# Softmax in the transposed layout, with the mask rows transposed by DMA

### Which function is being tuned?

```python
def _L0_gnn_ref(hidden, adj, A_interval, a_rel, t_rel, time_w):
    e_struct = jnp.einsum('bid,bjd,rd->bijr', hidden, hidden, a_rel)
    tenc = jnp.cos(A_interval[..., None] * time_w)      # A_interval is adj
    e_time = jnp.einsum('bijt,rt->bijr', tenc, t_rel)
    e = leaky_relu(e_struct + e_time, negative_slope=0.2)
    idx = jnp.clip(adj - 1, 0, 4)[..., None]
    sel = jnp.take_along_axis(e, idx, axis=-1)[..., 0]
    alpha = jnp.where((adj >= 1) & (adj <= 5), sel, -9e15)
    alpha = softmax(alpha, axis=-1)
    return jnp.einsum('bij,bjd->bid', alpha, hidden)

# x: (16, 1024, 256) float32, adj: (16, 1024, 1024) int32
x = _layernorm(x + _L0_gnn_ref(x, adj, adj, a_rel, t_rel, time_w), axis=-1)
```

### What does the change do?

Each tile's scores are now held transposed: the partitions are the elements that a softmax row sums over, and the rows lie along the free axis, so the exponentials come out as the last product needs its weights. The blocks of a tile are the stored ones below the diagonal and TensorE's transposes of those beside it. The mask rows are made as bf16 and transposed by a DMA from SBUF to SBUF. In place of each row's own extreme, one maximum of the batch is subtracted; it is found from the leaky scores' maxima, one TensorE transpose and two reductions. A column of ones beside x gives the row sums in the last product, which is 258 wide. The leaky ReLU of s + c is made as 0.2 (s + ReLU(4 (s + c))), which is less by 0.2 c everywhere and so leaves the softmax alone. x is loaded a second time for the transposes, two tiles at once, and the scaled x is split from PSUM. The output is stored in half batches. A guard again sends unusual inputs to a general path.

```diff
+LOADED = 16
+PREP = 14
+SCORES = 12
+ROWS_LOADED = 10
+ADJ_LOADED = 8
+SPLIT = 6
+CONVERTED = 5
+TURNED = 4
 ADJ_SLOTS = 4
+BITS_SLOTS = 2
+MASK_SLOTS = 4
...
+    DS = D + 2
...
+            def load_adj(j, loop):
+                until(sp, bits_ready, j - ADJ_SLOTS + 1, loop, PAIR)
+                sp.dma_start(adj_rows[:, j % ADJ_SLOTS, :], adj_tiles[:, at(j, loop, 1), :].rearrange("p a j -> p (a j)")).then_inc(adj_loaded[j % ADJ_SLOTS], 16)
+            def turn_mask(k, loop):
+                until_all(sp, loop, (bits_ready, k + 1, PAIR), (masked_ready, k - MASK_SLOTS + 1, PAIR))
+                sp.wait_ge(ident_ready, 1)
+                sp.dma_start_transpose(maskT[:, k % MASK_SLOTS, :, :], bits[:, k % BITS_SLOTS, :]).then_inc(mask_turned[k % MASK_SLOTS], 16)
...
-            def make_mask(j, loop):
-                until_all(pool, loop, (adj_loaded[j % ADJ_SLOTS], 16 * (j // ADJ_SLOTS + 1), 16 * PAIR // ADJ_SLOTS), (low_ready, j - 1, PAIR))
-                pool.tensor_scalar(mask[:, j % 2, :], adj_rows[:, j % ADJ_SLOTS, :], -1.0, -MASKED, ALU.add, ALU.mult).then_inc(mask_ready, 1)
+            def convert(j, loop):
+                until_all(pool, loop, (adj_loaded[j % ADJ_SLOTS], 16 * (j // ADJ_SLOTS + 1), 16 * PAIR // ADJ_SLOTS),
+                          (mask_turned[(j - BITS_SLOTS) % MASK_SLOTS], 16 * ((j - BITS_SLOTS) // MASK_SLOTS + 1), 16 * PAIR // MASK_SLOTS))
+                pool.tensor_scalar(bits[:, j % BITS_SLOTS, :], adj_rows[:, j % ADJ_SLOTS, :], -1.0, MASKED, ALU.add, ALU.mult).then_inc(bits_ready, 1)
...
-            def split_ax(g, loop):
-                until(pool, ax_hi_ready, g + 1, loop, PAIR)
-                pool.tensor_tensor(ax_lo[:, g % TILES, :, :], ax[:, g % 2, :, :], ax_hi[:, g % TILES, :, :].bitcast(F32),
-                                   ALU.subtract).then_inc(ax_lo_ready, 1)
...
+            def raise_pT(q, loop):
+                until(act, probs_ready, q + 1, loop, PAIR)
+                until(act, o_ready, q - 1, loop, PAIR)
+                act.activation(pT_hi[:, q % 2, :, :], probs[:, q % 2, :, :], ACT.Copy).then_inc(pT_hi_ready, 1)
+            def raise_xT(g, loop):
+                half, c = g // TILES % 2, g % TILES
+                until(act, xT_ready, g // 2 + 1, loop, PAIR // 2)
+                until(act, group_multiplied, (g // TILES - 1) * GROUPS + GROUPS_TO_ROW[c + 1], loop, 2 * GROUPS)
+                act.activation(xT_hi[:, half, :, c * P:(c + 2) * P], ps_x[:].rearrange("p k t i -> p k (t i)"), ACT.Copy)
+                for d in range(DC):
+                    last = act.activation(ax_hi[:, c:c + 2, d, :], ps_x[:, d, :, :], ACT.Copy, scale=a_cols[:, d, 0:1])
+                last.then_inc(ax_hi_ready, 1)
+            def exponentials(q, loop):
+                half = q // TILES % 2
+                until(act, masked_ready, q + 1, loop, PAIR)
+                until(act, neg_max_ready, q // TILES + 1, loop, 2)
+                act.activation(probs[:, q % 2, :, :], probs[:, q % 2, :, :], ACT.Exp, bias=neg_max[:, half:half + 1],
+                               scale=1.0).then_inc(probs_ready, 1)
+            def scale_o(q, loop):
+                until(act, inv_ready, q + 1, loop, PAIR)
+                if q % TILES == 0:
+                    until(act, out_stored[q // TILES % 2], 32 * (q // PAIR), loop, 32)
+                act.activation(y[:, q // TILES % 2, q % TILES, :], ps_o[:, q % 2, 0:D], ACT.Copy,
+                               scale=inv[:, q % PAIR:q % PAIR + 1]).then_inc(o_scaled, 1)
...
+            def steep_scores(s, loop):
+                batch, half = s // TILES, s // TILES % 2
+                for k, (row, column, count) in enumerate(SETS[s % TILES]):
+                    n = batch * GROUPS + GROUPS_BEFORE[s % TILES] + k
                     until(act, group_multiplied, n + 1, loop, 2 * GROUPS)
-                    until(act, group_stored, n - 1, loop, 2 * GROUPS)
-                    act.activation(slope[:, n % 2, 0:width], ps_scores[:, n % 2, 0:width], ACT.Identity,
-                                   bias=neg_c[:, 1:2], scale=SLOPE).then_inc(slope_ready, 1)
...
+                    until(act, masked_ready, (batch - 2) * TILES + row + 1, loop, PAIR)
+                    act.activation(blocks_of_row(half, row, column, count),
+                                   ps_scores[:, n % 2, 0:count * P].rearrange("p (c i) -> p c i", i=P), ACT.Relu,
+                                   bias=steep_c[:, 0:1], scale=STEEP).then_inc(steep_ready, 1)
...
+            def mask_scores(q, loop):
+                c, half = q % TILES, q // TILES % 2
+                until_all(dve, loop, (mask_turned[q % MASK_SLOTS], 16 * (q // MASK_SLOTS + 1), 16 * PAIR // MASK_SLOTS),
+                          (group_stored, (q // TILES + 1) * GROUPS, 2 * GROUPS),
+                          (sT_ready, q // TILES * (TILES - 1) + c, 2 * (TILES - 1)), (pT_lo_ready, q - 1, PAIR))
+                if c > 0:
+                    dve.tensor_tensor(probs[:, q % 2, 0:c, :], ps_sT[:, 0:c, :], maskT[:, q % MASK_SLOTS, 0:c, :], ALU.add)
+                dve.tensor_tensor(probs[:, q % 2, c:TILES, :], blocks_of_column(half, c), maskT[:, q % MASK_SLOTS, c:TILES, :],
+                                  ALU.add).then_inc(masked_ready, 1)
+            def lower_pT(q, loop):
+                until(dve, pT_hi_ready, q + 1, loop, PAIR)
+                dve.tensor_tensor(pT_lo[:, q % 2, :, :], probs[:, q % 2, :, :], pT_hi[:, q % 2, :, :].bitcast(F32),
                                   ALU.subtract).then_inc(pT_lo_ready, 1)
...
-            def join_lows(q, loop):
-                t, slot = q % TILES, q % PAIR
-                if t == TILES - 1:
-                    return
-                until(dve, masked_part, q // TILES * (TILES - 1) + t + 1, loop, 2 * (TILES - 1))
-                dve.tensor_tensor(low[:, slot:slot + 1], lows[:, slot, 0:1], lows[:, slot, 1:2], ALU.min).then_inc(low_ready, 1)
...
+            def lower_xT(g, loop):
+                half, c = g // TILES % 2, g % TILES
+                until(dve, ax_hi_ready, g // 2 + 1, loop, PAIR // 2)
+                dve.tensor_tensor(xT_lo[:, half, :, c * P:(c + 2) * P], ps_x[:].rearrange("p k t i -> p k (t i)"),
+                                  xT_hi[:, half, :, c * P:(c + 2) * P].bitcast(F32), ALU.subtract)
+                for d in range(DC):
+                    last = dve.scalar_tensor_tensor(out=ax_lo[:, c:c + 2, d, :], in0=ps_x[:, d, :, :], scalar=a_cols[:, d, 0:1],
+                                                    in1=ax_hi[:, c:c + 2, d, :].bitcast(F32), op0=ALU.mult, op1=ALU.subtract)
+                last.then_inc(ax_lo_ready, 1)
+            def leaky_scores(s, loop):
+                batch, half = s // TILES, s // TILES % 2
+                for k, (row, column, count) in enumerate(SETS[s % TILES]):
+                    place = GROUPS_BEFORE[s % TILES] + k
+                    n = batch * GROUPS + place
+                    until_all(dve, loop, (steep_ready, n + 1, 2 * GROUPS))
+                    blocks = blocks_of_row(half, row, column, count)
+                    dve.tensor_tensor_reduce(out=blocks, in0=ps_scores[:, n % 2, 0:count * P].rearrange("p (c i) -> p c i", i=P),
+                                             in1=blocks, scale=SLOPE, scalar=-3.0e38, op0=ALU.add, op1=ALU.max,
+                                             accum_out=maxes[:, half, place:place + 1]).then_inc(group_stored, 1)
+            def column_maximum(n, loop):
+                until(dve, group_stored, (n + 1) * GROUPS, loop, 2 * GROUPS)
+                dve.tensor_reduce(column_max[:], maxes[:, n % 2, :], AX_X, ALU.max).then_inc(column_max_ready, 1)
+                until(dve, column_max_ready, n + 1, loop, 2)
+                dve.tensor_scalar(spread_max[:], ones[:], column_max[:, 0:1], None, ALU.mult).then_inc(spread_ready, 1)
+            def batch_maximum(n, loop):
+                until(dve, max_turned, n + 1, loop, 2)
+                dve.tensor_reduce(neg_max[:, n % 2:n % 2 + 1], ps_small[:, 0:P], AX_X, ALU.max, negate=True).then_inc(neg_max_ready, 1)
             def invert(q, loop):
-                until(dve, probs_ready, q + 1, loop, PAIR)
-                dve.reciprocal(inv[:, q % PAIR:q % PAIR + 1], sums[:, q % PAIR:q % PAIR + 1]).then_inc(inv_ready, 1)
+                until(dve, o_ready, q + 1, loop, PAIR)
+                dve.reciprocal(inv[:, q % PAIR:q % PAIR + 1], ps_o[:, q % 2, D:D + 1]).then_inc(inv_ready, 1)
...
             def step(q, loop):
                 if present(q + 1, loop):
                     mask_scores(q + 1, loop)
                 normaliser(q, 0, loop)
                 if present(q, loop):
-                    invert(q, loop)
-                if present(q + 1, loop):
-                    join_lows(q + 1, loop)
+                    lower_pT(q, loop)
                 normaliser(q, 1, loop)
-                if present(q, loop):
-                    lower_pT(q, 0, loop)
```

(224 more changed lines are left out.)

202 lines of the change are left out of this document (76 added, 126 removed).

### What does the profiler show before the change?

The page is one execution under the profiler, slowest core; times in us unless marked ns, Lnnn a source line. Parts: engine busy times, 40 slices in busy tenths (PEclk is TensorE's granted clock), DMA queues, the critical chain, the costliest instruction groups (busy, mean ns, idle before and its releaser), DMA issues.

```text
span 838.7 us, 20232 instructions
## 1 busy us (share of the span) xinstructions
PE 787.7 (94%) x5956; PEld 751.1 (90%) x5956; DVE 709.8 (85%) x1944; ACT 521.0 (62%) x1081; POOL 586.5 (70%) x769
## 2 busy tenths in 40 slices
PE   5899999999989999799998999989999899999994
PEld 3699999999979999799997899979998899999994
DVE  4688998999969898598986999779896898989895
ACT  4666666666646756466665666556665566675663
POOL 2767677686856868468694786947768577686853
PEclk9999999999999999999999999999999899999998
DMA  5112334244152532424333343323424135243413
GB/s 188 64 63 92 124 126 156 86 145 159 65 177 67 171 125 98 142 87 151 125 104 136 118 137 109 131 109 125 164 75 170 70 125 176 77 163 139 158 46 101
DMA packets 54312, 101.56 MB, mean 121 GB/s; under 512 B 5072, under 2 KB 37840, under 8 KB 54224
## 3 DMA queue, kind: packets, MB, share of 16 engines
q1 hardware_dynamic: 52496, 100.68, 34.9%
q10 hardware_dynamic: 1728, 0.01, 0.1%
HBM read 83.89 MB, written 16.78 MB: 120 GB/s over the span
## 4 chain that ended last, share of the span: by engine, by line
POOL 48%; issue 32%; PE 8%; DVE 7%; ACT 2%; POOLq 2%; DMA 1%; ACTq 0%; SPq 0%; DVEq 0%
POOL mask L357 14%; POOL y L376 12%; POOL y L382 8%; POOL ax_lo L371 7%; POOL x_hi L364 5%; PE ps_o L845 3%; PE ps_scores L825 2%; POOL x_lo L366 2%; DVE pT_lo L577 1%; DVE probs L588 1%; PE ps_pT L795 1%; DVE probs L595 1%; ACT slope L430 1%; DVE low L604 1%; POOLq L271 1%
## 5 line engine op out<-in xcount | busy, mean ns | idle before, releaser
L845 PE MATMUL ps_o<-x_hi,pT_hi 128*128 128x256 f32 x1024 | 301.3, 294 | 0.7 <-issue 0.7
L845 PE MATMUL ps_o<-x_hi,pT_lo 128*128 128x256 f32 x1024 | 290.8, 284 | 0.0
L845 PE MATMUL ps_o<-x_lo,pT_hi 128*128 128x256 f32 x1024 | 290.7, 284 | 0.0
L441 ACT ACTIVATE probs<-probs,low 128x1024 f32<-128x1024 f32 x128 | 147.6, 1153 | 207.6 <-DVE low L604 192.3
L371 POOL TENSOR_TENSOR ax_lo<-ax,ax_hi 128x256 fp32r<-128x256 f32 x128 | 94.1, 735 | 216.1 <-ACT ax_hi L447 215.2
L845 PEld LDWEIGHTS ps_o<-x_hi,pT_hi 128*128 128x128 f32 x1024 | 197.2, 193 | 1.9 <-issue 1.3
L845 PEld LDWEIGHTS ps_o<-x_lo,pT_hi 128*128 128x128 f32 x1024 | 197.3, 193 | 0.0
L845 PEld LDWEIGHTS ps_o<-x_hi,pT_lo 128*128 128x128 f32 x1024 | 196.7, 192 | 0.0
L614 DVE SCALAR_TENSOR_TENSOR scores<-ps_scores,neg_c,slope 128x384 f32<-128x384 f32 (+2 forms) x176 | 113.7, 654 | 78.4 <-ACT slope L430 78.0
L577 DVE TENSOR_TENSOR pT_lo<-ps_pT,pT_hi 128x512 fp32r<-128x512 f32 x256 | 165.7, 678 | 0.8 <-ACT pT_hi L420 0.8
L420 ACT ACTIVATE pT_hi<-ps_pT 128x512 fp32r<-128x512 f32 x256 | 139.1, 602 | 32.7 <-PE ps_o L845 13.5
(11 more groups left out here) (71 smaller groups left out, 1111.7 us busy)
## 6 DMA issues: line engine op xcount, KB each, us to landing
adj_rows<-in_adj_dram SPq DMA_DIRECT2D x128, 512.0 KB, 4.7
x_rows<-in_x_dram SPq DMA_DIRECT2D x64, 256.0 KB, 2.8
out_dram<-y SPq DMA_DIRECT2D x15, 1024.0 KB, 8.4
out_dram<-y SPq DMA_DIRECT2D x1, 768.0 KB, 3.7
out_dram<-y SPq DMA_DIRECT2D x1, 256.0 KB, 3.7
a_cols<-in_L_gnn_a_rel_dram ACTq DMA_DIRECT2D x2, 2.5 KB, 4.2
w_col<-in_L_gnn_time_w_dram ACTq DMA_DIRECT2D x1, 0.2 KB, 4.5
t_cols<-in_L_gnn_t_rel_dram ACTq DMA_DIRECT2D x1, 1.2 KB, 5.4
```

Source lines behind the costliest of these rows:

```text
L441: act.activation(probs[:, q % 2, :], probs[:, q % 2, :], ACT.Exp, bias=low[:, q % PAIR:q % PAIR + 1], scale=-1.0, accum_out=sums[:, q % PA ...
L845: last = pe.matmul(ps_o[:], left[:, q % 2, c, :], right[:, half, c, :], start=(c == 0 and m == 0), stop=(c == TILES - 1 and m == 2))
```

### How fast was the old version?

| | before |
|---|---|
| median of 3 runs | 840.2 us |
| span of the profiled execution | 838.7 us |
| TensorE busy | 787.7 us (94%) |
| VectorE busy | 709.8 us (85%) |
| GpSimd busy | 586.5 us (70%) |
| ScalarE busy | 521.0 us (62%) |
| DMA | 101.56 MB, 35% of the 16 engines' span |

### Faster or slower?

The changed kernel takes 975.2 us (median of 4 runs) against 841.0 us (also 4 runs) before: a ratio of 1.160, with a 95% interval of 1.157 to 1.162. It is slower by 134 us, where 745 us was forecast.

A forecast was written before the change was run, and what follows sets the result against it. TensorE, busy 94% of the span, was taken as the bound: about 108 us less work takes 840 to 732 us, and 13 us for lead-in and waits gives 745 us, between 705 and 820.

The forecast's parts named there:

- eight transposes a tile: TensorE's transposes of the probabilities go, 0.87 us a tile or 111 us over 128 tiles; about 108 us less in all.
- the split of the probabilities: On VectorE, now reading two SBUF operands of 1024 columns: 1.38 us, equal to the two halves of 0.68 us before.
- if TensorE stays the limit: Condition for the whole kernel's time to fall by about 108 us, from 840 to 732; VectorE must not take over.
- the only term for waits: 13 us added for a lead-in of 14 tiles instead of 12 and VectorE's waits on GpSimd where both read SBUF.
- A term that was too small: VectorE's busy time, forecast to fall from 709.8 to about 635 us, 5.0 us a tile against 5.7 for TensorE.
- the joined minima: VectorE's joining of the two minima, which the change removes: 62.2 us less work.
- The rival named: Transposing DMA queues behind a 512 KB load; at 13 us to landing, about 910 us; any slowdown over 0.3% had chance 0.15.

### Why was the prediction wrong?

**What was right.** The prediction said that TensorE gives up eight transposes a tile, 0.87 us each time, which leaves it about 108 us less work in all. Most of that did go: with x split 8 tiles ahead again and ScalarE's ReLU taken first, TensorE is busy 695.5 us against 787.7 before, 92 us less. It also said that the split of the probabilities, which now reads SBUF, costs what it did from PSUM: it takes 1.33 us a tile against 1.36. The Trainium skill, "VectorE: DVE Perf Modes", section "The TRN2 errata — SBUF-src ops pay a fixed extra latency per instruction", gives (N+151)/0.96 ns for the addition of two fp32 tensors. By that, as an estimate, 1024 columns take 1224 ns; in the trace the 82 subtractions that ran while GpSimd had no instruction take 1209 to 1222 ns, which agrees.

**The main cause.** The prediction summed the work of each engine and let the time fall with TensorE's "if TensorE stays the limit". That step failed: TensorE was idle for 237 us of the changed kernel, against 51 us before. The order in which the engines hand the work on was not followed, and the only term for waits was 13 us, which also had the lead-in in it. The change also cut the lead of GpSimd's split of x from 8 tiles to 6, which the prediction does not mention. The first product of a batch needs the split of all eight tiles of the batch. With 6 tiles of lead the last of them stands in GpSimd's program behind the residual of the last tile of the batch before, which needs that tile's product; so the products of two batches can't follow on each other. TensorE waits once a batch, 88.0 us in all and 5.75 us in the stretch shown, its clock is granted at 0.50 afterwards, and the tile's product takes 5.0 us instead of 2.95. With the lead put back to 8 alone, the changed kernel took 894.2 us instead of 975.2. The kernel before, with only its lead cut to 6, took 961.4 us instead of 840.6.

**The second cause.** ScalarE's step puts the ReLU of new scores behind the exponential and the scaling of the output. The scaling used to need a reciprocal of sums that the exponential had already given. Now the sums come out of the product, so VectorE takes the reciprocal after the product and after its own split work, ScalarE waits 168.9 us for it, and VectorE in turn waits 163.5 us for the ReLU before it can go on to the next mask. With the ReLU taken first, and nothing else changed, the kernel took 931.0 us. That edit moved the ReLU ahead of the exponential as well, so how much belongs to the scaling and how much to the exponential stays open.

**Together.** With x split 8 tiles ahead and the ReLU first (the mended kernel), the transposed softmax took 803.5 us, 0.956 of the kernel before. So this kernel gains 37 us on the one before, and the shorter lead and ScalarE's order lose 172. Their single effects from there, 127.5 and 90.7 us, add up to more than both together; that a wait in one engine hides part of the other is the likely reason, and was not shown. Nor is all of the 37 us shown to be the new layout's: the kernel before, whose VectorE waited 78.0 us for ScalarE's slopes, was not run with the slopes taken first. Its TensorE was idle for 51 us in all.

**A term that was too small.** VectorE was forecast at 635 us busy; it is 685.5, and 707.6 in the mended kernel. First, 709.8 us less the 62.2 us of the joined minima is 647.6, so that 12.6 us were taken off for which no row is named. Second, neighbours overlap the joining: counted without it, VectorE of the kernel before is busy for 661.2 us, which is 48.6 us less and not 62.2. Third, the check of each batch (29.7 us over its five lines) and the maxima (12.9 us) were left out, against 8.6 us for the extremes that they replace. Why VectorE is busy for another 22 us in the mended kernel is open, but for 6.2 us of the split of the probabilities (169.6 to 175.8).

**The rest of the way to 745 us.** In the mended kernel VectorE is busy 88% of the span and TensorE 87%. TensorE is idle for 105 us there, 43.7 of them in wait for VectorE's mask additions and 22.5 for its split of the probabilities. So TensorE alone does not set the time there either. What mending those waits would bring was not tried.

**The rival named.** The prediction's way to a slower kernel was the transposing DMA, at 13 us to landing. It landed in 3.2 us (median), and GpSimd waited for it 12.2 us in the whole run. The kernel that took 803.5 us has the same DMA in it, landing in 4.3 us, so the slowdown came from elsewhere. The Trainium skill, "Advanced Engine Details and Errata", section "X-Bar Transpose (TRN2)", says that such transposes are as fast as regular DMAs. The plain load of 256 KB took 2.9 us here, and 3.6 in the kernel of 803.5 us, so the transposes come near it but took 0.3 and 0.7 us longer.

### What carries over to other kernels?

When a change touches how far ahead an engine prepares something, write down for each such constant which instruction of which step consumes it and what stands before it in the preparing engine's program. A lead that puts the last preparation of a group behind something that needs the group before (here 6 tiles of lead against a batch of 8, behind the residual of the last tile) ties one batch's start to the end of the one before, however little work is involved. Leads of 6 and 8 were run. With 7 the last split would stand just ahead of that residual in GpSimd's program; whether that is enough was not tried. And when a value starts to come from a later stage (here the row sums, from the product instead of the exponential), look at every in-order queue where its consumer stands ahead of something urgent.

### What did the runs show that was not expected?

A stall of 5.75 us at the border costs more than its length, as the next tile's product runs at half clock and takes 2.05 us longer. The mean granted clock is 0.985 with both waits mended, 0.951 with only the lead put back, and 0.925 in the changed kernel, so the second wait costs clock too, once the first is mended. Mending one of two waits brought 81 or 44 us, and mending both brought 172. VectorE's subtraction of two SBUF operands of 1024 columns took 1.33 us on average. The 82 of 128 that ran while GpSimd had no instruction took 1.22 us, and the 46 beside an instruction of GpSimd 1.52 us on average. In the mended kernel, in which GpSimd is busy 71% of the time instead of 50%, 98 ran beside GpSimd and the average is 1.37 us. That the two hinder each other is what these figures suggest; no run changed GpSimd's work alone.
